# Token-shifted x moved from ScalarE to DMA, base counts moved to GpSimd, and a reordered first round

**Trace summary.** How to read it: one execution, slowest core, us unless ns; L and a number is a source line. 1 busy time by engine, 2 the same in 40 slices (tenths; PEclk the granted TensorE clock), 3 DMA queues, 4 the chain that set the end, 5 groups by cost and what they waited for, 6 DMA issues and landing times. The chain is left out here.

```text
span 2265.3 us, 68490 instructions
## 1 busy us (share of the span) xinstructions
PE 2004.4 (88%) x29232; PEld 1123.7 (50%) x29232; DVE 1337.6 (59%) x1930; ACT 1411.7 (62%) x2454; POOL 1194.9 (53%) x556
## 2 busy tenths in 40 slices
PE   7899999686998989989899899998988889989885
PEld 5566665232455444554445544555444554445542
DVE  1377777536566655566555665656656566566653
ACT  3366666255676666766667666666666666666643
POOL 1000000203775757757577575775757767577630
PEclk9899999788999999999999999999999999999988
DMA  3000000013233322333223332233322333223301
GB/s 113 0 2 2 1 2 1 0 51 72 57 95 76 93 50 58 95 77 86 56 59 96 76 86 55 60 95 76 86 53 63 95 77 81 53 67 77 76 2 38
DMA packets 49071, 133.53 MB, mean 59 GB/s; under 512 B 15316, under 2 KB 18688, under 8 KB 46976
## 3 DMA queue, kind: packets, MB, share of 16 engines
q1 hardware_dynamic: 48768, 129.15, 23.1%
HBM read 26.34 MB, written 2.10 MB: 13 GB/s over the span
## 5 line engine op out<-in xcount | busy, mean ns | idle before, releaser
L913 POOL TENSOR_TENSOR part<-part,rot 128x1024 f32<-128x1024 f32 x192 | 457.0, 2380 | 395.2 <-DMA part<-raw 395.2
L920 POOL TENSOR_TENSOR qk<-part,qk 128x1024 f32<-128x1024 f32 x184 | 438.4, 2383 | 9.0
L1010 PE MATMUL ps_b<-wvo,xs 128*32 128x512 f32 x3072 | 385.0, 601 | 12.5 <-ACT vw L1290 9.1
L1431 DVE TENSOR_TENSOR qk<-ps_a,rot 128x512 f32<-128x512 f32 x384 | 259.1, 685 | 147.6 <-ACT raw L1268 99.6
L1268 ACT ACTIVATE raw<-ps_a 128x512 f32<-128x512 f32 x384 | 225.4, 587 | 173.3 <-PE ps_a L976 169.8
L1290 ACT ACTIVATE vw<-ps_b 128x512 f32<-128x512 f32 x384 | 223.4, 594 | 162.4 <-PE ps_b L1010 161.8
L926 POOL TENSOR_TENSOR prob<-prob,sinv 128x1024 f32<-128x1024 f32 x96 | 183.8, 1914 | 168.2 <-DVE sinv L1479 168.1
L1271 ACT ACTIVATE sqr<-raw 128x512 f32<-128x512 f32 x384 | 242.3, 631 | 36.4 <-ACT raw L1268 1.5
L976 PE MATMUL ps_a<-xs_hi,wqk_hi 128*128 128x512 f32 x384 | 176.4, 459 | 43.2 <-DVE qk L1431 39.9
L1079 PE MATMUL ps_o<-vw,probT 128*32 128x128 f32 x5952 | 195.3, 279 | 14.4 <-ACT probT L1300 9.7
L1079 PEld LDWEIGHTS ps_o<-vw,probT 128*32 128x32 f32 x5952 | 168.7, 112 | 70.4 <-ACT probT L1300 51.7
(11 more groups left out here) (182 smaller groups left out, 3410.0 us busy)
## 6 DMA issues: line engine op xcount, KB each, us to landing
part<-raw SPq DMA_DIRECT2D x768, 128.0 KB, 2.3
w_load<-in_b_wqk SPq DMA_DIRECT2D x6, 1024.0 KB, 5.1
rot<-in_b_rot SPq DMA_DIRECT2D x6, 1024.0 KB, 4.9
w_load<-in_b_wvT SPq DMA_DIRECT2D x6, 512.0 KB, 3.6
w_load<-in_b_wo SPq DMA_DIRECT2D x6, 512.0 KB, 4.5
w<-in_b_w SPq DMA_DIRECT2D x6, 342.0 KB, 3.0
w<-in_b_w SPq DMA_DIRECT2D x6, 171.0 KB
a_up<-in_x SPq DMA_DIRECT2D x4, 256.0 KB, 4.1
```

Source lines behind the costliest of these rows:

```text
L913: nc.gpsimd.tensor_tensor(part[:, s, :, :], part[:, s, :, :], rot[:, side, 1:2, :].broadcast_to([P, 2, T]), ALU.mult).then_inc(pool_sin.ha ...
L920: nc.gpsimd.tensor_tensor(qk[:, c:c + 2, WIN:], part[:, s, :, :], qk[:, c:c + 2, WIN:], ALU.add)\
L1010: mm = nc.tensor.matmul(ps_b[32 * j:32 * j + 32, w % 2, :], xs[:, r % 2, w * WIN:(w + 1) * WIN], wvo[:, j, :, :].rearrange("p g n -> p (g ...
L1431: nc.vector.tensor_tensor(qk[:, ORDER[i], WIN:], ps_a[:, 1, i % 2, :], rot[:, side, 0, :], ALU.mult)\
```

**Old kernel.**

| | before |
|---|---|
| time, median of 3 runs | 2265.81 us (2263.5 to 2271.12) |
| profiled execution: time / span | 2267.07 us / 2265.3 us |
| mean granted TensorE clock | 0.965 |
| TensorE matmul busy | 2004.4 us (88%) |
| ScalarE busy | 1411.7 us (62%) |
| VectorE busy | 1337.6 us (59%) |
| GpSimd busy | 1194.9 us (53%) |

**Reference program.**

```python
def shift_tokens(t):                       # second half of the channels, one token late
    a, s = jnp.split(t, 2, -1)
    s = jnp.pad(s, ((0, 0), (1, 0), (0, 0)))[:, :-1]
    return jnp.concatenate([a, s], -1)

def attn_layer(x, Wqkv, qs, ksc, Wo):      # x is (4, 512, 128); 16 heads of 64, windows of 32
    q, k, v = jnp.split(x @ Wqkv, 3, -1)   # then by heads
    q, k = l2norm(q) * qs, l2norm(k) * ksc
    q = q * cos * scale + rotate_half(q) * sin * scale
    k = k * cos * inv + rotate_half(k) * sin * inv
    out = local_attention(q, k, v)         # each window sees itself and the one before
    return out.transpose(0, 2, 1, 3).reshape(b, n, INNER) @ Wo

def ffn_layer(x, g, bln, W1, b1, W2, b2):
    xn = (x - mu) / jnp.sqrt(var + 1e-05) * g + bln
    a, gate = jnp.split(xn @ W1 + b1, 2, -1)
    return a * jax.nn.gelu(gate, approximate=False) @ W2 + b2

for i in range(6):
    x = attn_layer(shift_tokens(x), Wqkv[i], q_scale[i], k_scale[i], Wo[i]) + x
    x = ffn_layer(shift_tokens(x), ln_g[i], ln_b[i], W1[i], b1[i], W2[i], b2[i]) + x
```

**Change tried.** Four things are changed. The shifted copy `xs` that the projections and value products read is written by four DMA transfers of SyncE's queue in place of two ScalarE activations; for rounds 2 to 23 they are issued ahead of the third swap of the round before. (The second shifted copy, `xs2`, of the layer norm, stays on ScalarE.) The base counts of both halves are added by GpSimd in place of SyncE, and the store of x1 comes behind the first two shifts. The four products of the first layer's value weights go to four PSUM banks in place of two, and the first projection waits for two of their copies in place of four. In round 0 the first scores, their maxima and differences, and the last two value windows are moved from the first slot into the front, between the spreads; the first projections of round 1 wait for 14 scaled chunks in place of 16.

```diff
--- before.py
+++ after.py
@@ -216,6 +216,8 @@
         with nc.Block() as block:
             @block.gpsimd
             def _(pool):
+                for s in signals:
+                    pool.sem_inc(s.handle, s.per)
                 pool.wait_ge(w_in["wqk"], 16)
                 pool.wait_ge(act_up.handle, act_up.at(0, 2))
                 pool.sem_inc(pool_seen, 1)
@@ -246,8 +248,6 @@
                 for dst, src in ((cmask32, "a_cmask"), (headcol, "a_headcol"), (rowmask, "a_rowmask"),
                                  (wproj, "a_wproj"), (wff1, "a_wff1"), (wff2, "a_wff2")):
                     sp.dma_start(dst[:], d[src]).then_inc(consts_in, 16)
-                for s in signals:
-                    sp.sem_inc(s.handle, s.per)
                 sp.dma_start(w_load[:].rearrange("p c n -> p (c n)"), d["b_wqk"][0, :, :]).then_inc(w_in["wqk"], 16)
                 sp.dma_start(rot[:].rearrange("p a b t -> p (a b t)"), d["b_rot"]).then_inc(w_in["rot"], 16)
                 sp.dma_start(gains[:], d["b_gains"][0, :, :]).then_inc(w_in["gains"], 16)
@@ -769,7 +769,8 @@
         pe_wvo, act_wvo = sig("pe_wvo", 4), sig("act_wvo", 4)
         pool_rot, pool_wqk = sig("pool_rot", 4), sig("pool_wqk", 2)
 
-        act_xs, pool_xs = sig("act_xs", 3), sig("pool_xs", 1)
+        xs_in = [sig("xs_in%d" % n, 16 * 4) for n in range(2)]
+        act_xs, pool_xs = sig("act_xs", 1), sig("pool_xs", 1)
         pe_qk, act_raw, act_sqr, pe_n2 = sig("pe_qk", NC), sig("act_raw", NC), sig("act_sqr", NC), sig("pe_n2", NQUAD)
         swapped = [sig("swapped%d" % n, 16 * 4 * len(range(n, NQ, RING))) for n in range(RING)]
         dve_cos, pool_sin, pool_qk = sig("dve_cos", NC), sig("pool_sin", NQ), sig("pool_qk", NQ)
@@ -790,7 +791,7 @@
         f_z, f_mean, f_xc, f_sq, f_var = sig("f_z", 2), sig("f_mean", 2), sig("f_xc", 2), sig("f_sq", 2), sig("f_var", 2)
         f_ln, f_rstd, f_y, f_t, f_tok = sig("f_ln", 2), sig("f_rstd", 2), sig("f_y", 2), sig("f_t", 2), sig("f_tok", 2)
         f_out = sig("f_out", 32)
-        signals = [v for v in list(locals().values()) if isinstance(v, Signal)] + swapped
+        signals = [v for v in list(locals().values()) if isinstance(v, Signal)] + swapped + xs_in
 
         def rounds(front, slot, last):
             front()
@@ -806,6 +807,10 @@
             last = j - RING if j >= RING else max(range(j, NQ, RING)) - NQ
             return last + 1
 
+        def weight_bank(l, j):
+
+            return ps_a[:, 1 if l else 1 - j // 2, j % 2, :]
+
         def norm_bank(i):
 
             return (ps_a[:, 1, 0, :], ps_a[:, 1, 1, :], ps_o[:], ps_n[:])[i % QUAD]
@@ -813,12 +818,6 @@
         with nc.Block() as block:
             @block.sync
             def _(sp):
-                sp.dma_start(x1, xT[:]).then_inc(x1_out, 16)
-                for s in signals:
-                    sp.sem_inc(s.handle, s.per)
-                sp.sem_inc(pool_wqk.handle, pool_wqk.per)
-                sp.sem_inc(pool_rot.handle, pool_rot.per)
-
                 def load(dst, name, l):
                     src = d["b_" + name]
                     if name != "rot":
@@ -847,10 +846,23 @@
                     sp.wait_ge(dve_ff.handle, dve_ff.at(l * NB, 0))
                     load(vec[:], "vec", l)
 
+                def shift(r):
+                    if r >= 2:
+                        sp.wait_ge(pe_vw.handle, pe_vw.at(r - 1, 0))
+                        sp.wait_ge(pool_xs.handle, pool_xs.at(r - 2, 1))
+                    if r >= NB:
+                        sp.wait_ge(dve_ff.handle, dve_ff.at(r - NB + 1, 0))
+                    for n in range(4):
+                        rows, late = slice(32 * n, 32 * n + 32), n // 2
+                        sp.dma_start(xs[rows, r % 2, late:], xT[rows, batch_at(r, T - late)])\
+                            .then_inc(xs_in[r % 2].handle, 16)
+
                 def swaps(r):
 
                     for j in range(NQ):
                         s = j % RING
+                        if j == 2 and 0 < r < ROUNDS - 1:
+                            shift(r + 1)
                         sp.wait_ge(act_raw.handle, act_raw.at(r, 2 * j + 2))
                         sp.wait_ge(pool_qk.handle, pool_qk.at(r, before(j)))
                         for n in range(4):
@@ -859,6 +871,9 @@
                                 .then_inc(swapped[s].handle, 16)
 
                 def front():
+                    shift(0)
+                    shift(1)
+                    sp.dma_start(x1, xT[:]).then_inc(x1_out, 16)
                     load_ffn(0)
                     swaps(0)
 
@@ -883,6 +898,11 @@
 
             @block.gpsimd
             def _(pool):
+                for s in signals:
+                    pool.sem_inc(s.handle, s.per)
+                pool.sem_inc(pool_wqk.handle, pool_wqk.per)
+                pool.sem_inc(pool_rot.handle, pool_rot.per)
+
                 def tables(l):
 
                     pool.wait_ge(w_in["wqk"], l * 16 + 16)
@@ -901,7 +921,7 @@
                             .then_inc(pool_rot.handle, 1)
 
                 def low_part(r):
-                    pool.wait_ge(act_xs.handle, act_xs.at(r, 3))
+                    pool.wait_ge(act_xs.handle, act_xs.at(r, 1))
                     pool.wait_ge(pe_qk.handle, pe_qk.at(r, 0))
                     nc.gpsimd.tensor_tensor(xs_lo[:], xs[:, r % 2, :], xs_hi[:].bitcast(F32), ALU.subtract)\
                         .then_inc(pool_xs.handle, 1)
@@ -968,7 +988,7 @@
 
                     if i == 0:
                         pe.wait_ge(pool_wqk.handle, pool_wqk.at(r // NB, 2))
-                        pe.wait_ge(act_xs.handle, act_xs.at(r, 3))
+                        pe.wait_ge(act_xs.handle, act_xs.at(r, 1))
                         pe.wait_ge(pool_xs.handle, pool_xs.at(r, 1))
                     if i >= 2:
                         pe.wait_ge(dve_cos.handle, dve_cos.at(r, i - 1))
@@ -990,12 +1010,12 @@
                         pe.wait_ge(w_in["wvT"], l * 16 + 16)
                         pe.wait_ge(w_in["wo"], l * 16 + 16)
                         pe.wait_ge(dve_cos.handle, dve_cos.at(l * NB, NC if l else 0))
-                    if j >= 2:
+                    if j >= 2 and l:
                         pe.wait_ge(act_wvo.handle, act_wvo.at(l, j - 1))
                     half = slice(64 * (j % 2), 64 * (j % 2) + 64)
                     for g in range(NG):
                         c = 2 * g + j // 2
-                        mm = nc.tensor.matmul(ps_a[:, 1, j % 2, g * P:(g + 1) * P], wvT[half, c, :], wo[half, c, :],
+                        mm = nc.tensor.matmul(weight_bank(l, j)[:, g * P:(g + 1) * P], wvT[half, c, :], wo[half, c, :],
                                               start=g == 0, stop=g == NG - 1, skip_group_check=True)
                     mm.then_inc(pe_wvo.handle, 1)
 
@@ -1126,7 +1146,7 @@
                 def front():
                     for j in range(4):
                         value_weights(0, j)
-                    pe.wait_ge(act_wvo.handle, act_wvo.at(0, 4))
+                    pe.wait_ge(act_wvo.handle, act_wvo.at(0, 2))
                     for i in range(NC):
                         project(0, i)
                         if i >= HELD:
@@ -1134,8 +1154,14 @@
                         if i % QUAD == 1 and i > QUAD:
                             head_sums(0, i // QUAD - 1)
                     head_sums(0, NQUAD - 1)
-                    for q in range(NQUAD):
-                        norms(0, q)
+                    norms(0, 0)
+                    norms(0, 1)
+                    scores(0, 0, 0)
+                    scores(0, 0, 1)
+                    norms(0, 2)
+                    for w in range(NW - HELD, NW):
+                        weighted_values(0, w)
+                    norms(0, 3)
 
                 def slot(r):
                     rn = r + 1
@@ -1149,12 +1175,13 @@
                             weighted_values(rn, w)
 
                     if r == 0:
-                        pe.wait_ge(dve_qk.handle, dve_qk.at(r, NC))
+                        pe.wait_ge(dve_qk.handle, dve_qk.at(r, NC - 2))
                         chunks(0, 2)
-                    scores(r, 0, 0)
-                    scores(r, 0, 1)
-                    for w in range(NW - HELD, NW):
-                        weighted_values(r, w)
+                    else:
+                        scores(r, 0, 0)
+                        scores(r, 0, 1)
+                        for w in range(NW - HELD, NW):
+                            weighted_values(r, w)
                     chunks(2, 4)
                     scores(r, 1, 0)
                     scores(r, 1, 1)
@@ -1245,15 +1272,8 @@
                     nc.scalar.activation(dst[0:64, :], xT[0:64, batch_at(r)], ACT.Copy).then_inc(done.handle, 1)
                     nc.scalar.activation(dst[64:P, 1:T], xT[64:P, batch_at(r, T - 1)], ACT.Copy).then_inc(done.handle, 1)
 
-                def shift(r):
-                    if r >= 2:
-                        act.wait_ge(pe_vw.handle, pe_vw.at(r - 1, 0))
```

(32 more changed lines are left out.)

**Effect.** The edit saved 1.1% of the run time.

| | before | after |
|---|---|---|
| time, median | 2266.4 us (4 runs, 2263.5 to 2271.12) | 2243.64 us (4 runs, 2239.04 to 2245.0) |
| ratio to before, 95% interval | | 0.9894 (0.9872 to 0.9916) |
| profiled execution: time / span | 2267.07 / 2265.3 us | 2242.74 / 2241.0 us |
| mean granted TensorE clock | 0.965 | 0.964 |
| TensorE matmul busy | 2004.4 us | 2002.8 us |

The kernel became 1.1% faster. ScalarE lost 26.3 us of work, which is not yet a reason, since TensorE, whose work did not change, is the engine that is nearly full. In a later session the same changed kernel measured 0.986 (0.9835 to 0.9886) of the kernel before.

A forecast was written before the change was run, and what follows sets the result against it. The prediction took TensorE as nearly saturated in the rounds, with 1.1 us of waits a round. Savings of 16.5 + 4.5 + 1.8 + 1 = 23.8 us gave 2242 us, range 2228 to 2257 us.

The forecast's parts named there:

- the main cause: In the rounds: TensorE's waits for value copies and scaled q/k, 1.1 us a round, lie behind ScalarE's two copies of 1.25 us.
- The small terms: Second half's start, 1.8 us saved, and first round's moved scores and value products, 1 us saved.
- the second half's start: First projection waits for two weight copies instead of four; shifted x arrives about 1 us later by DMA; 1.8 us saved.
- The term of the rounds: Shifted copies as DMA let the Ln come about 0.9 us sooner: 0.75 us in each of 22 rounds, 16.5 us.
- The kernel's start: ScalarE idles until 11.21 us for SyncE's counts, first transposes end at 6.42 us; GpSimd counting saves 4.5 of 4.8 us.
- The first round's order: Round 0: moved scores and value products shorten the stretch behind the first spreads; GpSimd's first division still waits; 1 us saved.
- The other side: In the rounds: extra transfers delay swapped chunks, divisions and turns 0.8 us each round, tail gain fails: 2277 us; slower 0.04.

**Why the prediction was right, and which terms were off.**

The prediction was 2242 us; 2243.64 us were measured. The direction, the main cause and the total held. The small terms were off: for the second half's start and the first round together 2.8 us had been forecast, and the stretch that holds both became 1.1 us shorter, while the rounds gave 19.1 us in place of 16.5. That these misses cancel, and that the total came out within 2 us, is partly luck: the same changed kernel had a median of 2235.77 us in a later session.

**The main cause.** In each round ScalarE wrote the shifted x with two copies of 1.25 us together, and they stood in its list ahead of a value copy and of the layer norm's Ln. TensorE, nearly full, waited behind both: 0.41 us a round for the value copies and 0.68 us for chunks that VectorE could scale only after it had normalised. With the copies gone from there the first wait vanished and the second fell to 0.31 us, and the 23 rounds took 19.1 us less. With the two copies alone put back on ScalarE, both waits returned in full (5.8 and 9.5 us in 14 rounds), the kernel took 2256.7 us, and a round at full clock took 0.88 us more, which is 19.4 us in 22 rounds. A fit over all rounds, with the time at 1.2 GHz taken out, gives 0.71 us a round and 16 us.

**It is the place, not the engine's load and not DMA.** With the same two ScalarE copies moved into a gap in which ScalarE waited for TensorE anyway, the kernel took 2240.0 us, 16.6 us less than with them ahead of the Ln, at the same amount of ScalarE work. With the Ln moved ahead of the copies instead, they stood in the way of the value copies: that wait grew to 1.33 us a round and the kernel took 2259.5 us. Both waits of TensorE have to be served.

**The term of the rounds.** The prediction took 0.75 us in each of 22 rounds from a bound of 1.1 us of waits, 16.5 us. The traces of the two kernels show 0.78 us less waiting a round, and 19.1 us less from the first layer norm to the last. The place of the two copies alone is worth 16.6 us, which is what lies between the kernel with them ahead of the Ln and the kernel with them in a gap. So the mechanism was right, and the size too, as far as the copies go; the Ln came 0.93 us sooner, as estimated. What makes up the other 2.5 us of the 19.1 is not shown.

**The kernel's start.** ScalarE waited for the semaphores' base counts, and GpSimd was free to add them. ScalarE started at 6.05 us instead of 11.21 us, 5.2 us sooner, where the prediction had taken 4.5 from a bound of 4.8. That bound was the end of all eight transposes, but the first copy needs only four of them and started before the eighth was done. By the second half's start 3.9 us were left in this pair of traces, as the first half spent 71.8 us at 1.2 GHz in the changed kernel and 68.4 us in the kernel before. A second trace of the changed kernel with 68.3 us at that clock started the second half 5.1 us sooner than the kernel before, and a trace of another kernel with the same first half and 68.4 us started it 5.9 us sooner. With the first half's counts alone back on SyncE it started at 488.1 us, as late as before. So the whole gain appears to carry through at equal clock; single traces are thin ground for it.

**The second half's start.** The prediction said that the shifted x comes 1 us later by DMA and that 1.8 us are saved all the same. ScalarE's high part, the first step behind the shifted x, came 1.64 us later, counted from the start of the half (2.93 us before, 4.57 us after), and the cause is not the DMA. The four transfers had landed at 3.68 us, about when the prediction had them, but GpSimd was still adding base counts, and that of the transfers' own semaphore, the last but one in its list of signals, came at 4.49 us. With the copies on ScalarE and the counts still on GpSimd the high part came at 4.20 us, again released by a count. What the prediction left out is that GpSimd counts more slowly than SyncE (one count each 78 ns, against 59 ns), and that the high part waits for a count late in its list. The first projection started 1.2 us sooner (6.69 us against 7.88 us behind the start), where 1.8 had been forecast.

**The first round's order.** The prediction gave it 1 us. TensorE did come early to the first turn (its transposes of the divided probabilities), and then waited 3.79 us for GpSimd; with the old order it waited 0.48 us and turned 0.4 us sooner. GpSimd's first multiplication stands in its list behind the rotation of round 1's first chunk, which began 70.89 us behind the half's start, and 69.57 us with the old order. The prediction had named a hold by GpSimd, through the swapped chunk, and still credited 1 us; the credit was wrong. How much of the later rotation comes from the moved scores, maxima and differences is not shown: the last projection of round 0, ahead of them, was already 0.72 us later in that trace.

**The other side.** The prediction's strongest way to a slower kernel was that the extra transfers hold up the swapped chunks. They did not: TensorE's wait for GpSimd's divided probabilities was 32.3 us before and 32.1 us after in 1000 us of rounds, and the transfers landed in a median of 2.0 and 2.6 us while nobody waited for them. The page "DMA: Bandwidth & Descriptors" of the Trainium skill, section "Anatomy of one DMA — SWDGE (gpsimd) path", gives a fixed cost of about 2.0 us for a transfer issued by GpSimd. The trace is near it for these transfers of SyncE: a median of 2.0 us from issue to landing for those of 64.0 KB and 2.6 us for those of 63.9 KB. Its section "Rules for kernel authors" says to issue a transfer early and wait late, so that this cost overlaps with other work. By that rule, the trace agrees: the transfers stand ahead of the third swap of the round before, and in a round of the changed kernel the high part, at 1017.34 us, started with no idle time of ScalarE in front of it.

**What stays open.** With the copies back on ScalarE the kernel was still 9.9 us faster than before. The earlier start (up to 5.2 us) and the stretch from the second half's start to VectorE's first subtraction of a layer norm's mean (111.56 us against 113.51 us, 2.0 us) make 7.2 us of it. The rest, 2.7 us, is not explained: 11 rounds at full clock differ from the kernel before by 0.08 us on average, while the fit over all rounds has them 0.17 us shorter each. Nor is it explained why this stretch took 111.4 to 111.6 us in three traces with ScalarE's copies and 112.4 to 113.2 us in three with the transfers, all with the new order of the first round; the later high part is 0.4 us of it.

**What to carry to other kernels.**

When the full engine waits a few tenths of a microsecond in each round, look at what stands in the list of its releaser ahead of the releasing instruction, and move what nobody needs yet into a gap in which that engine waits itself; another engine or DMA is needed only if there is no gap. Check every wait that hangs on the same list: serving the Ln alone only shifted the wait to the value copies. Work that is moved forward in a start-up stage gains nothing when the next meeting point waits for a third engine, so follow that engine's chain first.

**What the runs showed that I had not expected.**

- GpSimd adds base counts more slowly than SyncE. At the second half's start its 62 counts began from 483.8 to 488.5 us, one each 78 ns, while SyncE's 60 in the kernel before began from 488.2 to 491.6 us, one each 59 ns. At the kernel's start GpSimd gained all the same, since nothing stood ahead of its counts: 59 of them ran from 0.7 to 5.2 us, where SyncE's 59 had run from 7.8 to 11.2 us, behind its loads.
- The time at 1.2 GHz differs between executions of code that is the same. Over the first half it was 61.4 to 78.7 us in kernels with one and the same first half, and these started the second half from 480.26 us (the least) to 486.77 us (the most). In the rounds the changed kernel had 46.7 us in one trace and 36.7 us in another, and all eight traces span 26.2 to 46.7 us. At 0.32 us lost per microsecond, by a fit over the rounds of all traces, that span is 6.6 us, more than any of the small terms here, which is why single rounds at full clock were read beside the medians.
